# When the small index transfers of a graph layer are issued: a new timetable for 80 GpSimd DMAs

## The chip, the cores and the metric

One core of a Trainium2 chip runs the whole program. The metric is the device time of one execution in microseconds (us), lower is better. The engines are named as in the profile: PE is TensorE (PEld its weight loads), DVE is VectorE, ACT is ScalarE, POOL is GpSimd, SP is SyncE.

## The reference

A graph network of three layers over 20000 nodes with 512 features and 5000 edges, the edges sorted by destination, then a residual and a LayerNorm:

```python
def _sage_conv(h, src, dst, Wl, bl, Wr):
    msg = h[src]
    s = jax.ops.segment_sum(msg, dst, num_segments=N_NODES)
    cnt = jax.ops.segment_sum(jnp.ones((src.shape[0], 1), h.dtype), dst, num_segments=N_NODES)
    agg = s / jnp.maximum(cnt, 1.0)
    return agg @ Wl.T + bl + h @ Wr.T
...
for Wl, bl, Wr, g, b in params:          # three layers
    h = residual + _sage_conv(h, src, dst, Wl, bl, Wr)
    h = _layer_norm(h, g, b)
    h = _prelu(h, a_prelu)
    residual = h
...
x = _layernorm(x + h)
```

## The kernel before

**Tiles, units and slots.** The nodes are reordered into 157 tiles of 128 rows. The first 40 tiles (ET = 40) hold the nodes that have incoming edges, the other 117 the rest. Two tiles make a unit; a layer has 79 units (UL = 79), of which 20 are edge units. Every engine runs its own program over slots T = -1, 0, 1, ..., one slot a unit, three layers in a row; `Unit(T)` is the unit whose products PE makes in slot T. Units 0 to 19 of a layer are plain, and from then on the order is edge, plain, plain: the edge units are at T = 20, 23, 26, ..., 77 (`EDGE_AT`).

**What PE does in slot T.** It transposes the two tiles of unit T+1 (L371, `turn`), sums messages if unit T+1 is an edge unit (L383), and multiplies unit T by the layer's own weights in three passes of high and low halves (L390), for an edge unit also the mean of its messages by the second weight. In slots 1 to 14 of the first layer it also counts signs (L350, L351), three edge tiles a slot, from tiles that ACT writes (L535, L536).

**The chain around POOL.** After PE has finished unit T-1: DVE adds the bias (L783), ACT squares and sums (L504, L510, the tile `veps`), POOL takes the power -0.5 (L661, `root`, the tile `rstd`), DVE scales (L791, `normal`), POOL adds the shift (L667, `add_shift`, the tile `y`), ACT takes the part (L519), and two slots later DVE makes the PReLU (L796, `prelu`, reads two SBUF tiles) and SP stores. PE's products of unit T+1 wait for `normal` of unit T-1, since there are two `ps_z` buffers. ACT's sign tiles stand behind L519 in its queue.

**POOL's queue in slot T of the first layer**, strictly in this order: `root(T-1)`; two gathers of x for unit T+3 (L632); in an edge slot two gathers of messages for unit T+3 (L655); the index transfers of the table below (L708, L715); in slots 23 and 39 a small add to a weight (L621); `add_shift(T-1)`. In layers 2 and 3 there are no x gathers.

**The index transfers.** 40 gathers of 128 node numbers each (L708, `node_found`), one for each edge tile, in batches of 8; when a batch has landed, DVE turns it into `node_get` and `node_put` in slot `KNOWN_SLOT` (`find_edge_nodes`, L764 to L769: slots 16, 28, 40, 52, 64), four slots ahead of the first edge unit that needs it. And 40 scatters of slot numbers (L715, `slot_of_node`), one for each edge tile, of nodes already known; the second layer reads them from slot 93 on. Each is an indirect DMA of 4 bytes for each of 128 partitions, and each slot in which one is issued is written in the two lists `NODE_SLOT` and `PUT_SLOT`.

Of the kernel before, what the change touches and what calls it, by code (L numbers as in the profile page):

```python
# [28 lines left out]
def build_program(nc, x, wT, bl, g, b, a_prelu, ident_in, const_in, edge_cols_in, edge_last_in, edge_rows_in,  # L29
# [3 lines left out]
    ET = edge_cols_in.shape[2]  # L33
# [5 lines left out]
    edge_units = [(t, t + 1) for t in range(0, ET, 2)]  # L39
    plain_units = [tuple(range(t, min(t + 2, NT))) for t in range(ET, NT, 2)]  # L40
    UL = len(edge_units) + len(plain_units)
# [3 lines left out]
    LEAD = len(plain_units) - 2 * len(edge_units) + 1  # L45
# [7 lines left out]
    EDGE_AT = [l * UL + ORDER.index(tiles) for l in range(L) for tiles in edge_units]  # L53
# [30 lines left out]
    with ExitStack() as ctx:  # L84
# [119 lines left out]
        BATCH = 8  # L204
        BATCHES = -(-ET // BATCH)
        KNOWN_SLOT = [EDGE_AT[BATCH // 2 * b] - 4 for b in range(BATCHES)]

        EARLY, HALF = 18, 11
        NODE_SLOT = [2 + t if t < EARLY else EDGE_AT[(t - EARLY) // 2] + 1 + t % 2 for t in range(ET)]
        PLACES = EDGE_AT[1:HALF] + [T + i for T in EDGE_AT[HALF:len(edge_units)] for i in range(3)] + [UL, UL + 1, UL + 2]  # L210
        PUT_SLOT = PLACES[:ET]
        COUNT_SLOT = 0
        COUNTS_A_SLOT = 3
        TABLE_SLOT = COUNT_SLOT + 1 + -(-ET // COUNTS_A_SLOT)
        SRC_AHEAD = 6
        assert all(NODE_SLOT[t] < KNOWN_SLOT[t // BATCH] < PUT_SLOT[t] for t in range(ET)) and TABLE_SLOT + 3 < LEAD - 1 and PUT_SLOT[0] > TABLE_SLOT + 4
        assert len(PUT_SLOT) == ET and PUT_SLOT[-1] + 2 < EDGE_AT[len(edge_units)] - SRC_AHEAD


        ident_in_sem, const_in_sem = sem("ident_in_sem"), sem("const_in_sem")  # L220
# [394 lines left out]
        def gpsimd_program(pool):  # L615
# [74 lines left out]
            for T in range(-3, UNITS + 7):  # L690
# [13 lines left out]
                for t in range(ET):  # L704
                    if T == NODE_SLOT[t]:
                        if t == 0:
                            pool.wait_ge(node_stored, 16)
                        pool.indirect_dma_start(node_found[:, t:t + 1], None, node_dram,  # L708
                                                bass.IndirectOffsetOnAxis(rank_row[:, t:t + 1], 0)).then_inc(nodes_found[t // BATCH], 16)
                    if T == PUT_SLOT[t]:  # L710
                        if t == 0:
# [313 lines left out]
```

## Time and profile before

| | |
|---|---|
| time, median of 3 runs | 2123.23 us (2122.77 to 2123.59) |
| time of the profiled execution | 2123.23 us, span 2121.4 us |
| PE busy | 2040.8 us, 96% of the span |
| DVE busy | 1768.1 us, 83% |
| POOL busy | 1523.5 us, 72% |
| ACT busy | 1218.7 us, 57% |
| granted TensorE clock, mean | 0.985 |
| first layer | up to about 720 us |

The shares are means over three layers. POOL's share in the 40 slices of the span is eight tenths in the first layer (it has the x gathers there), five to six in the second, and seven to eight in the third. A slot's pitch is the distance of PE's first transposes (L371) of two slots in a row.

### The profile page before, as it was taken

The numbers are of one execution on the slowest core, as the hardware profiler recorded it, in microseconds if no ns is written. First come the engines' busy times: TensorE is split into PE (matmuls) and PEld (weight loads), VectorE is DVE, ScalarE is ACT, GpSimd is POOL, SyncE is SP. The second block draws the span as 40 slices with busy tenths as digits, with TensorE's granted clock in tenths as the row PEclk, the third lists the DMA queues.
The fourth block names the chain that finished last, engine by engine and source line by source line (L and its number), as shares of the span: only waits on it lengthen the run. The fifth ranks groups of instructions, "written<-read, shape, count | busy, mean of one in ns | idle before, by whom it ended". The sixth has DMA issues, their size and how long they took to land.

```text
span 2121.4 us, 30987 instructions
## 1 busy us (share of the span) xinstructions
PE 2040.8 (96%) x10302; PEld 1684.3 (79%) x10302; DVE 1768.1 (83%) x2603; ACT 1218.7 (57%) x2565; POOL 1523.5 (72%) x1198
## 2 busy tenths in 40 slices
PE   6998999999999999999999999999999999999992
PEld 4877888888888788888888888887788888888881
DVE  7868999999899788777777777789888999899992
ACT  3854544554444455444444444468887777777774
POOL 2888888888888656555555555468888888888886
PEclk8999999999999999999999999999999999999996
DMA  5557666666666545444444444355655555555542
GB/s 180 198 201 238 204 220 229 212 213 201 212 203 208 156 157 172 163 146 146 146 146 145 146 149 149 124 184 209 218 209 199 198 192 196 199 199 195 190 165 87
DMA packets 180942, 387.46 MB, mean 183 GB/s; under 512 B 20107, under 2 KB 20552, under 8 KB 180782
## 3 DMA queue, kind: packets, MB, share of 16 engines
q1 hardware_dynamic: 142222, 271.80, 37.2%
q0 software_dynamic: 38560, 113.67, 16.1%
q8 instruction: 83, 1.36, 0.3%
q14 instruction: 77, 0.63, 0.1%
HBM read 220.81 MB, written 164.79 MB: 182 GB/s over the span
## 4 chain that ended last, share of the span: by engine, by line
PE 76%; POOL 5%; DVE 3%; issue 2%; ACT 0%; POOLq 0%; ACTq 0%; DVEq 0%
PE ps_z L390 63%; PE ps_t L371 7%; PE ps_s L383 5%; POOL y L667 2%; POOL out L684 1%; PE ps_z L408 1%; POOL rstd L661 1%; DVE hout L796 1%; DVE o_sb L838 1%; POOL orstd L673 1%; DVE y L791 1%; DVE hT_lo L773 0%; DVE ps_z L783 0%; POOL omove L676 0%; DVE sumT L822 0%
## 5 line engine op out<-in xcount | busy, mean ns | idle before, releaser
L390 PE MATMUL ps_z<-w_hi,hT_hi 128*128 128x512 f32 x1884 | 763.0, 405 | 3.8 <-DVE y L791 3.8
L390 PE MATMUL ps_z<-w_lo,hT_hi 128*128 128x512 f32 x1884 | 746.6, 396 | 0.0
L390 PE MATMUL ps_z<-w_hi,hT_lo 128*128 128x512 f32 x1884 | 745.2, 396 | 0.0
L504 ACT ACTIVATE junk<-ps_z 128x512 f32<-128x512 f32 x471 | 280.1, 595 | 733.0 <-DVE ps_z L783 591.0
L667 POOL TENSOR_TENSOR y<-y,shift 128x1024 f32<-128x1024 f32 (+1 forms) x237 | 576.0, 2430 | 173.7 <-DVE y L791 170.4
L796 DVE SCALAR_TENSOR_TENSOR hout<-hout,slope_less,y 128x1024 f32<-128x1024 f32 (+1 forms) x237 | 455.9, 1924 | 3.5 <-ACT hout L519 3.5
L390 PEld LDWEIGHTS ps_z<-w_hi,hT_lo 128*128 128x128 f32 x1884 | 354.8, 188 | 85.7
L390 PEld LDWEIGHTS ps_z<-w_hi,hT_hi 128*128 128x128 f32 x1884 | 356.0, 189 | 77.3 <-issue 2.6
L390 PEld LDWEIGHTS ps_z<-w_lo,hT_hi 128*128 128x128 f32 x1884 | 355.6, 189 | 76.0
L661 POOL TENSOR_TENSOR rstd<-veps,minus_half 128x2 f32<-128x2 f32 (+1 forms) x237 | 261.4, 1103 | 205.0 <-ACT veps L510 204.3
L783 DVE TENSOR_TENSOR ps_z<-ps_z,bias_rows 128x512 f32<-128x512 f32 x314 | 213.5, 691 | 186.5 <-PE ps_z L390 172.0
L773 DVE TENSOR_TENSOR hT_lo<-ps_t,hT_hi 128x1024 fp32r<-128x1024 f32 (+1 forms) x237 | 286.7, 1210 | 86.6 <-ACT hT_hi L492 82.9
L791 DVE SCALAR_TENSOR_TENSOR y<-ps_z,rstd,gain 128x512 f32<-128x512 f32 x471 | 329.2, 738 | 32.9 <-POOL rstd L661 32.8
L519 ACT ACTIVATE hout<-y 128x1024 f32<-128x1024 f32 (+1 forms) x237 | 249.8, 1054 | 59.4 <-POOL y L667 56.5
L371 PEld LDWEIGHTS ps_t<-ident,hin 128*128 128x128 f32 x1884 | 220.6, 141 | 47.9 <-issue 18.0
L371 PE MATMUL ps_t<-ident,hin 128*128 128x128 f32 x1884 | 247.0, 274 | 11.4 <-DVE hT_lo L773 11.3
L492 ACT CAST hT_hi<-ps_t 128x1024 fp32r<-128x1024 f32 (+1 forms) x237 | 234.6, 990 | 20.2 <-PE ps_t L371 20.0
L684 POOL DMA_INDIRECT out<-o_sb,node_put x157 | 187.1, 1192 | 61.5 <-issue 60.9
L838 DVE SCALAR_TENSOR_TENSOR o_sb<-hout,o_sb 128x512 f32<-128x512 f32 x157 | 223.5, 1460 | 8.8
L632 POOL DMA_INDIRECT hin<-in_x,node_get x157 | 159.2, 1014 | 68.8 <-issue 34.4
L390 PE MATMUL ps_z<-w_hi,sT_hi 128*128 128x512 f32 x480 | 190.7, 397 | 4.3 <-DVE sT_lo L830 4.2
L390 PE MATMUL ps_z<-w_lo,sT_hi 128*128 128x512 f32 x480 | 189.9, 396 | 0.0
(133 smaller groups left out, 2210.7 us busy)
## 6 DMA issues: line engine op xcount, KB each, us to landing
h_scratch<-hout SPq DMA_DIRECT2D x156, 512.0 KB
hin<-h_scratch SPq DMA_DIRECT2D x156, 512.0 KB
x_by_slot<-hin SPq DMA_DIRECT2D x78, 512.0 KB
o_sb<-x_by_slot SPq DMA_DIRECT2D x78, 512.0 KB, 4.0
rowtab<-edge_row_table SPq DMA_DIRECT2D x60, 256.0 KB
stage<-in_WrT SPq DMA_DIRECT2D x3, 1024.0 KB
stage<-in_WlT SPq DMA_DIRECT2D x3, 1024.0 KB
hin<-in_x,node_get POOLq DMA_INDIRECT x157
```

The lines of the kernel that those rows point to most:

```text
L371: mm = pe.transpose(ps_t[:, j, k * P:(k + 1) * P], hin[u.r3][:, j, k * P:(k + 1) * P], ident[:])
L390: mm = pe.matmul(acc, a[:, k, :], ww[:, k, :], start=start, stop=stop and k == KC - 1 and a is a_lo)
L492: nc.scalar.copy(hT_hi[u.r2][:, 0:u.n].rearrange("p j k n -> p (j k n)"), ps_t[:, 0:u.n, :].rearrange("p j d -> p (j d)")).then_inc(high, 1)
L504: nc.scalar.activation(junk[j][:], ps_z[u.r2][:, j, :], ACT.Square, accum_out=ssq[u.r2][:, j:j + 1]).then_inc(squared, 1)
L519: nc.scalar.activation(hout[u.r3][:, 0:u.n, :], y[u.r2][:, 0:u.n, :], ACT.Relu, scale=-1.0).then_inc(parted, 1)
L661: nc.gpsimd.tensor_tensor(rstd[u.r2][:, 0:u.n], veps[u.r2][:, 0:u.n], minus_half[:, 0:u.n], ALU.pow).then_inc(rstd_done, 1)
L667: nc.gpsimd.tensor_tensor(y[u.r2][:, 0:u.n, :], y[u.r2][:, 0:u.n, :], moved, ALU.add).then_inc(shifted, 1)
L773: nc.vector.tensor_tensor(hT_lo[u.r2][:, 0:u.n].rearrange("p j k n -> p (j k n)"), ps_t[:, 0:u.n, :].rearrange("p j d -> p (j d)"), hT_hi[ ...
L783: nc.vector.tensor_tensor(acc, acc, bias_rows[:, u.l, :], ALU.add).then_inc(biased, 1)
L791: nc.vector.scalar_tensor_tensor(y[u.r2][:, j, :], ps_z[u.r2][:, j, :], rstd[u.r2][:, j:j + 1], gain[:, u.l, :], ALU.mult, ALU.mult).then_ ...
L796: nc.vector.scalar_tensor_tensor(hout[u.r3][:, 0:u.n, :], hout[u.r3][:, 0:u.n, :], slope_less[:, 0:1], y[u.r2][:, 0:u.n, :], ALU.mult, ALU ...
L838: nc.vector.scalar_tensor_tensor(o_sb[u.ring][:, j, :], hout[u.r3][:, j, :], 1.0, o_sb[u.ring][:, j, :], ALU.mult, ALU.add, accum_out=osum ...
```

## The change

Only two lists are written anew; no instruction is added or taken away.

```diff
-        EARLY, HALF = 18, 11
-        NODE_SLOT = [2 + t if t < EARLY else EDGE_AT[(t - EARLY) // 2] + 1 + t % 2 for t in range(ET)]
-        PLACES = EDGE_AT[1:HALF] + [T + i for T in EDGE_AT[HALF:len(edge_units)] for i in range(3)] + [UL, UL + 1, UL + 2]
-        PUT_SLOT = PLACES[:ET]
+        NODE_SLOT = [KNOWN_SLOT[0] - BATCH - 1 + t for t in range(BATCH)]
+        for batch in range(1, BATCHES):
+            beside = [T for T in EDGE_AT if KNOWN_SLOT[batch - 1] - 1 <= T < KNOWN_SLOT[batch] - 1]
+            NODE_SLOT += [beside[i * len(beside) // BATCH] for i in range(min(BATCH, ET - BATCH * batch))]
+        PUT_SLOT = [(EDGE_AT[:len(edge_units)] + [UL - 1])[t // 2 + 1] for t in range(ET)]
...
-        assert all(NODE_SLOT[t] < KNOWN_SLOT[t // BATCH] < PUT_SLOT[t] for t in range(ET)) and TABLE_SLOT + 3 < LEAD - 1 and PUT_SLOT[0] > TABLE_SLOT + 4
-        assert len(PUT_SLOT) == ET and PUT_SLOT[-1] + 2 < EDGE_AT[len(edge_units)] - SRC_AHEAD
+        assert NODE_SLOT[0] > 1 and TABLE_SLOT + 3 < LEAD - 1 and PUT_SLOT[0] > TABLE_SLOT + 4
+        assert PUT_SLOT[-1] + 2 < EDGE_AT[len(edge_units)] - SRC_AHEAD
```

The lists, worked out (edge slots are 20, 23, 26, ..., 77):

| | before | after |
|---|---|---|
| node gathers | one in each of slots 2 to 19; then one in each plain slot 21, 22, 24, 25, ... 51, 52 | one in each of slots 7 to 14; three in each of edge slots 20 and 23; two in each of edge slots 26 to 62 |
| slot scatters | one in each edge slot 23 to 50; then one in every slot 53 to 78, two in 79, one in 80 and 81 (40 in all) | two in each edge slot 23 to 77, two in 78 |
| index transfers in a group of three slots, 23 to 50 | 3: one, one, one | 4 (5 in slot 23): all in the edge slot |

## Rows read from the trace of the kernel before

**Rows 1.** The page, its part 1: busy time, share and instructions of each engine.
```profile
PE 2040.8 (96%) x10302; PEld 1684.3 (79%) x10302; DVE 1768.1 (83%) x2603; ACT 1218.7 (57%) x2565; POOL 1523.5 (72%) x1198
```

**Rows 2.** Timeline of PE: first transposes of slots 1, 7, 15, 18, 21, 23, 65.
```profile
45.73 1.03 PE L371 MATMUL ps_t<-ident,hin 128*128 128x128 f32 x8
...
87.37 1.06 PE L371 MATMUL ps_t<-ident,hin 128*128 128x128 f32 x8
...
147.52 1.03 PE L371 MATMUL ps_t<-ident,hin 128*128 128x128 f32 x8
...
174.26 1.78 PE L371 MATMUL ps_t<-ident,hin 128*128 128x128 f32 x8 [2.99 <-DVE hT_lo L773]
...
204.60 1.04 PE L371 MATMUL ps_t<-ident,hin 128*128 128x128 f32 x8
...
219.33 0.93 PE L371 MATMUL ps_t<-ident,hin 128*128 128x128 f32 x7
...
598.32 0.93 PE L371 MATMUL ps_t<-ident,hin 128*128 128x128 f32 x7
```

**Rows 3.** Stretches: us, busy of each engine, granted clock, DMA share, GB/s.
```profile
147.50:219.30 71.80, 64.15 (x315) 52.29 (x314) 60.30 (x85) 31.16 (x60) 61.54 (x48) 0.98 0.68 231
219.30:598.30 379.00, 376.84 (x1905) 311.86 (x1904) 346.30 (x485) 185.45 (x370) 320.79 (x247) 1.00 0.64 213
...
176.00:178.00 2.00, 2.00 (x7) 1.56 (x6) 2.00 (x7) 0.69 (x2) 1.48 (x2) 0.54 0.74 190
```

**Rows 4.** Timeline of POOL, slot 1 (two rows) and slot 11.
```profile
47.76 0.72 POOL L661 TENSOR_TENSOR rstd<-veps,minus_half 128x2 f32<-128x2 f32 x1 [6.30 <-ACT veps L510]
...
51.24 2.38 POOL L667 TENSOR_TENSOR y<-y,shift 128x1024 f32<-128x1024 f32 x1 [0.28 <-DVE y L791]
...
124.28 0.72 POOL L661 TENSOR_TENSOR rstd<-veps,minus_half 128x2 f32<-128x2 f32 x1
...
127.77 1.89 POOL L708 DMA_INDIRECT node_found<-node_of_rank,rank_row  x1 [0.30 <-issue]
...
132.06 0.72 POOL L661 TENSOR_TENSOR rstd<-veps,minus_half 128x2 f32<-128x2 f32 x1
```

**Rows 5.** Timeline of ACT, PE, DVE and POOL, slots 9 and 10.
```profile
108.83 1.06 ACT L519 ACTIVATE hout<-y 128x1024 f32<-128x1024 f32 x1 [2.51 <-POOL y L667]
...
111.77 0.24 PE L350 MATMUL ps_s<-sumT,ones_short 128*128 128x158 bf16 x1 [0.30 <-ACT sumT L536]
...
112.02 1.27 DVE L796 SCALAR_TENSOR_TENSOR hout<-hout,slope_less,y 128x1024 f32<-128x1024 f32 x1
...
112.24 1.89 POOL L708 DMA_INDIRECT node_found<-node_of_rank,rank_row  x1 [0.30 <-issue]
```

**Rows 6.** Timeline of DVE, slots 16 and 20.
```profile
167.10 3.00 DVE L768 TENSOR_SCALAR node_get<-offs 128x8 int32<-128x8 f32 x1
...
194.53 3.64 DVE L796 SCALAR_TENSOR_TENSOR hout<-hout,slope_less,y 128x1024 f32<-128x1024 f32 x1
```

**Rows 7.** Timeline of POOL: `root` at the start of slots 29, 35, 47, 48.
```profile
279.86 1.24 POOL L661 TENSOR_TENSOR rstd<-veps,minus_half 128x2 f32<-128x2 f32 x1 [2.78 <-ACT veps L510]
...
332.95 1.00 POOL L661 TENSOR_TENSOR rstd<-veps,minus_half 128x2 f32<-128x2 f32 x1 [1.27 <-ACT veps L510]
...
440.57 1.70 POOL L661 TENSOR_TENSOR rstd<-veps,minus_half 128x2 f32<-128x2 f32 x1
...
451.38 1.73 POOL L661 TENSOR_TENSOR rstd<-veps,minus_half 128x2 f32<-128x2 f32 x1
```

**Rows 8.** Waits of POOL from 219.3 to 598.3: us, times, longest.
```profile
POOL rstd L661 <- ACT veps L510: 15.5, 12, 2.8
```

**Rows 9.** Groups by line of POOL from 219.3 to 598.3 us.
```profile
L715 POOL DMA_INDIRECT slot_of_node<-slot_int,node_put x22 | 22.3, 1013 | 6.7 <-issue 6.7
L708 POOL DMA_INDIRECT node_found<-node_of_rank,rank_row x21 | 19.9, 949 | 6.4 <-issue 6.4
```

**Rows 10.** DMA issues of the whole span: the last number is us from issue to landing.
```profile
node_found<-node_of_rank,rank_row POOLq DMA_INDIRECT x40, 3.6
```

## The prediction

> **What bounds the kernel now.** I read the page's busy shares first. PE is at 96% and POOL at 72% [rows 1], but that is a mean over three layers, and the 80 moved transfers all lie in the first layer, so only that layer's stages count. Three stages matter there, and they are seen by the distance of PE's first transposes.
>
> Slots 1 to 6: six slots take 87.37 - 45.73 = 41.64 us, 6.94 each [rows 2]. PE is never idle there; this is PE's own pitch with the sign counts. Slots 7 to 14: eight slots take 147.52 - 87.37 = 60.15 us, 7.52 each, so something other than PE holds them. The timeline of POOL names it: in slot 11 POOL goes from `root` to `root` in 132.06 - 124.28 = 7.78 us without waiting for anything, and the node gather is 1.89 of it [rows 4]. PE feels it through ACT: L519 waits 2.51 us for POOL's `y`, the sign tiles stand behind L519, and PE's count waits for them [rows 5]. In slot 1, which has no index transfer, POOL needs from `root` to the end of `y` 51.24 + 2.38 - 47.76 = 5.86 us [rows 4], less than PE's pitch.
>
> Slots 15 to 20: 204.60 - 147.52 = 57.08 us. In the stretch 147.5 to 219.3 PE is busy 64.15 of 71.80 us, so 7.65 us are idle, and the granted clock falls to 0.54 after a stall of 2.99 us [rows 2, 3]. Half speed is 1.2 of 2.4 GHz. Behind these stalls DVE instructions stand for 3 us and more that have little to do: a 128x8 `node_get` took 3.00, a `prelu` 3.64 [rows 6], each beside POOL's `y` addition.
>
> Slots 23 to 64, 42 slots: 598.32 - 219.33 = 378.99 us, PE busy 376.84, clock 1.00 [rows 2, 3]. PE bounds this stage, but POOL is close behind: all that it waits for ACT is 15.5 us in 12 waits [rows 8]. The rest, 379.0 - 15.5 = 363.5 us, is work and the gaps between its instructions.
>
> **The change, part by part.**
>
> *Early part, slots 2 to 20.* Before, 18 node gathers fall in slots 2 to 19; after, 8 in slots 7 to 14 and three in slot 20. With a gather a slot POOL needs 7.78 against PE's 6.94, so it falls behind 0.84 us a slot. The rows show how long that is free: gathers began in slot 2 and PE lost nothing until slot 7, a cushion of five slots. Then slots 7 to 14 lost 60.15 - 8 x 6.94 = 4.6 us. After, the gathers begin in slot 7, the cushion lasts through slot 11, and three slots at 0.84 or less are lost: 1 to 2.5. Gain 2 to 4, I take 3.5, since the split of the first weight no longer falls among the slots where POOL lags.
>
> In slots 15 to 19 five gathers leave POOL (1.25 to 2.19 us each with the gap of 0.30), just where POOL is furthest behind. `y` starts and ends earlier, so the 3.00 us of `node_get` shrink, the message gathers of slot 17 come out sooner, and `prelu` of slot 20 no longer stands behind a late `y`. What is to be had is 7.65 us of idle time and about 1.7 us of half clock (some 3.8 us at 0.55): 9.3. The table work and `find_edge_nodes` of slots 15 and 16 stay in DVE's queue, so I leave 3.3 us of it: gain 6, with 3 and 8 as ends. Early part: -9.5 us, from -5 to -12.
>
> *Middle part, slots 23 to 64.* Before, 20 node gathers and 22 scatters; after, 29 and 28. POOL gets 15 more: 9 at 0.949 + 0.30 = 1.25 and 6 at 1.013 + 0.30 = 1.31 [rows 9], 11.3 + 7.9 = 19.2 us. 363.5 + 19.2 = 382.7 us is already more than the 379.0 that the stage took, so POOL becomes its bound. Two things come on top. The 12 waits were what kept POOL and DVE apart: `root` after a wait took 1.00, without one 1.70 to 1.73 [rows 7], because the port that DVE's `prelu` holds is then wanted by POOL. Nine waits vanish: 9 x 0.7 = 6.3. Three waits of 2.8 us follow the known slots (such as the one of slot 29 [rows 7]); there the chain through DVE is late by itself, and POOL finds `veps` missing still: I keep 2 of 2.8, 6 us. Sum 395.0, less 1.5 by which POOL may end the stage further behind than it began it: 393.5, or +14.5 against 379.0.
>
> The order inside a group of three slots makes it no better. The edge slot carries four or five transfers ahead of `add_shift`: before, slot 47 took 451.38 - 440.57 = 10.81 [rows 7]; with one more scatter and two node gathers 10.81 + 1.31 + 2.50 = 14.6, while PE gives an edge slot about 12.1. What queues behind them is `y` of that slot and `root` of the next, so `normal` on DVE, the products of the unit after and ACT's part. The two plain slots take 7.8 - 1.25 = 6.6 each: 27.8 a group, against 378.99 / 14 = 27.07 for PE with its stalls. Slot 23 with five transfers and the weight add costs some 17 us and throws POOL about 5 us behind at once, past any cushion.
>
> Ends of this part: low, all waits and collisions swallowed and the 3.7 us left over hidden in the lag: 0. High, every added DMA at 1.89 + 0.30 [rows 4], 32.9 us, and the three waits kept: 363.5 + 32.9 + 8.4 - 379.0 = 25.8, of which 20 is as far as I go, since the few such rows are all one meeting with `prelu` a slot.
>
> *Slots 65 to 81.* Before three scatters a group, after two, and none behind slot 78. PE bounds the groups either way; the turn of the layer hangs on the chain through `veps`. I take 0, at most -1.
>
> *Waits for the gathers.* The last gathers of a batch are issued in slot 26, 38, 50 or 62 and used in 28, 40, 52, 64. That is over 12 us even with POOL behind, and a landing takes 3.6 [rows 10]: 0. The scatters end in slot 78, the second layer reads from 93: 0. SP's queue is not touched; x gathers for unit T+3 have two slots to land.
>
> Sum: -9.5 + 14.5 = +5.0 on the profiled execution, whose own time of 2123.23 us is the median: 2128.2.
>
> **A rule weighed.** The row first: `prelu` began at 112.02 and ran 1.27; the node gather beginning at 112.24 took 1.89 where the mean is 0.949 [rows 5, 9], so a DMA issue loses about 0.94 to `prelu`. The Trainium skill (SBUF — State Buffer, Who interferes with whom) says that a VectorE instruction with two SBUF inputs contends with a GpSimd instruction that reads SBUF, not with one that only writes it, and infers that descriptor generation needs the write side. By it a `prelu` that meets a run of index transfers costs POOL nothing. The trace disagrees with it in that row.
>
> **The rivals.**
>
> *Faster: the meetings become free.* After the change POOL is inside a run of up to eight DMAs when `prelu` of the next slot comes. If the issue of a DMA doesn't lose its microsecond there (many of the 21 took 0.95 [rows 9]), one meeting a group costs nothing: 14 x 0.94 = 13 us less, and POOL's work falls to 393.5 - 13 = 380.5, +1.5. Then -9.5 + 1.5 = -8: 2115 (2112 to 2119). For it: the mean of 949 ns. Against it: 1.89 in slot 11 and slot 9. It decides if fewer than five of the 14 meetings are paid. It is the rule's result above.
>
> *They cancel.* Middle part at 5 to 13: the waits after the known slots go into POOL's lag (6 less) or half of the collisions don't come. 2119 to 2127.4, middle 2123.
>
> *Slower still: x arrives late.* With POOL 6 us and more behind, x gathers of plain slots are issued that much later, and PE's transposes wait for them. 14 groups by 1 us more: 2140. Against it: two slots of distance.
>
> *The change doesn't do what it says in the early part*: the loss of slots 15 to 20 is DVE's table work alone, gain 5 in place of 9.5: 2133, inside the forecast's range.
>
> **Chances.** 0.2% (4.2 us) is what a measurement here can tell. Forecast (2127.5 to 2136) 0.46, late x 0.05, cancel 0.27, free meetings 0.22. So slower 0.51, same 0.28, faster 0.21. The range goes to where about one in ten is left on each side: 2114.5 to 2137; the forecast's own range is 2127.5 to 2136.
>
> **What would show it.** Slots 7 to 14 in about 57 us in place of 60.15; first transposes of slot 21 at about 195 in place of 204.60; no clock at 0.54 near slot 18. From slot 23 on `root` with almost no wait for `veps`, edge slots of POOL at 14 to 15 us, and 42 slots in about 393 us in place of 379. PE idle waits on `normal` (L791) or `hT_lo` in slots after edge slots. Wrong if POOL's waits in the middle stay above 10 us, if the early part is not earlier, or if gathers issued in runs cost another price than single ones.

## The result, and the profile after

The kernel after takes 2155.97 us (median of 4 runs, 2155.31 to 2156.57), the kernel before beside it on the same chip 2123.0 us. The ratio is 1.0155, 95% interval 1.0138 to 1.0173: 33 us slower. The forecast was 2128.2 in a range of 2114.5 to 2137: the direction came true, the size was 6.6 times as large. The execution that was traced took 2152.8 us, so its stages explain 29.6 us and not 33; where the others spent 3 us more is not known. PE, DVE and ACT run the same instructions in the same order in both kernels; only POOL's order differs.

The page of after, part 1, which answers to [rows 1] (span 2151.0 us against 2121.4):

```profile
PE 2044.9 (95%) x10302; PEld 1685.6 (78%) x10302; DVE 1733.8 (81%) x2603; ACT 1217.9 (57%) x2565; POOL 1501.9 (70%) x1198
```

This line says little. POOL and DVE are each less busy than before, PE has 4 us more, and the kernel is 30 us longer. So most of the time went into waits, and the stages have to be read one by one. PE's first transposes of slots 1, 7, 15, 21, 23 and 65 are at 44.35, 85.90, 142.13, 198.54, 213.30 and 627.93 us; taken as in [rows 2] they give:

| slots | before, us | after, us | difference | forecast |
|---|---|---|---|---|
| up to slot 1 | 45.73 | 44.35 | -1.4 | 0 |
| 1 to 6 | 41.64 | 41.55 | -0.1 | 0 |
| 7 to 14 | 60.15 | 56.23 | -3.9 | -3.5 |
| 15 to 20 | 57.08 | 56.41 | -0.7 | -6 |
| 21 and 22 | 14.73 | 14.76 | 0.0 | 0 |
| 23 to 64 | 378.99 | 414.63 | +35.6 | +14.5 |
| 65 to 80 | 139.93 | 139.10 | -0.8 | 0 |

The start up to slot 1 varied from 44.35 to 46.33 us over all the kernels of this study, whatever their lists, so nothing is read from it. The stage that decides is slots 23 to 64. Its stretches in after (us, busy time of PE, PEld, DVE, ACT, POOL, granted clock, DMA share, GB/s), which answer to [rows 3]:

```profile
142.10:213.30 71.20, 63.89 (x315) 51.91 (x314) 60.67 (x85) 31.21 (x60) 55.67 (x45) 0.98 0.69 230
213.30:627.90 414.60, 385.02 (x1905) 315.52 (x1904) 320.75 (x480) 184.83 (x370) 319.59 (x261) 0.99 0.61 194
```

In the second row PE is idle for 414.6 - 385.0 = 29.6 us, where it was idle for 2.2 before, and busy for 8.2 us more with the same 1905 instructions. In three stretches of 3.4 us (from 244.2, 394.4 and 425.1 us) the granted clock is 0.50, each at one of the stage's seven stalls of 2.3 to 2.5 us, while the other four have none; half speed for 10.2 us can account for at most 5.1 of the 8.2. The rest is not explained: the kernel after_w, told below, is busy 3.6 us more than before in this stage at a granted clock of 1.00. POOL's busy time is 319.59 against 320.79 before, although it has 14 more instructions here. So it was not filled up. The waits of the same stretch, with us in total, times and longest, show it:

```profile
ACT hout L519 <- POOL y L667: 64.3, 22, 5.4
DVE y L791 <- POOL rstd L661: 51.9, 14, 4.8
POOL rstd L661 <- ACT veps L510: 41.6, 20, 2.9
...
PE ps_t L371 <- DVE hT_lo L773: 20.9, 13, 2.5
```

POOL's wait for `veps` was 15.5 us before [rows 8]. The forecast had it nearly vanish; it rose to 41.6. And `normal` (L791), which had waited 3.8 us for POOL's `rstd` before, waits 51.9 us in 14 waits, one for each group of three slots. Both engines wait for each other more. That is what a chain looks like whose links come late, not one with a full engine in it. Of POOL's 20 waits 14 stand at the head of an edge slot (1.4 to 2.8 us each): by then POOL has caught up, in every group. The other six, of 2.9 us, stand in slots 25, 28, 34, 43, 49 and 52.

One group, slots 56 to 58, shows the links. POOL in edge slot 56 and in slots 57 and 58 (start, us, engine, line, operation, what it waited):

```profile
549.88 0.89 POOL L661 TENSOR_TENSOR rstd<-veps,minus_half 128x2 f32<-128x2 f32 x1 [1.37 <-ACT veps L510]
...
556.20 1.01 POOL L715 DMA_INDIRECT slot_of_node<-slot_int,node_put  x1 [0.30 <-issue]
...
560.18 0.98 POOL L708 DMA_INDIRECT node_found<-node_of_rank,rank_row  x1 [0.30 <-issue]
561.17 2.42 POOL L667 TENSOR_TENSOR y<-y,shift 128x1024 f32<-128x1024 f32 x1
563.52 0.73 POOL L661 TENSOR_TENSOR rstd<-veps,minus_half 128x2 f32<-128x2 f32 x1
...
569.10 1.70 POOL L661 TENSOR_TENSOR rstd<-veps,minus_half 128x2 f32<-128x2 f32 x1
```

From `root` to the end of `y` POOL needs 561.17 + 2.42 - 549.88 = 13.7 us, and the next `root`, that of unit 56, comes behind it at 563.52. PE had finished unit 56 at 556.94 (the transposes of slot 57), and ACT's `veps` was ready at 558.89, so `rstd` is 4.6 us later than it could be. DVE and PE meanwhile:

```profile
564.29 1.41 DVE L791 SCALAR_TENSOR_TENSOR y<-ps_z,rstd,gain 128x512 f32<-128x512 f32 x2 [3.25 <-POOL rstd L661]
565.62 1.29 DVE L783 TENSOR_TENSOR ps_z<-ps_z,bias_rows 128x512 f32<-128x512 f32 x2
566.82 3.41 DVE L796 SCALAR_TENSOR_TENSOR hout<-hout,slope_less,y 128x1024 f32<-128x1024 f32 x1
570.15 1.11 DVE L822 SCALAR_TENSOR_TENSOR sumT<-over,sumT,ps_s 128x128 f32<-128x128 f32 x4
571.18 1.21 DVE L773 TENSOR_TENSOR hT_lo<-ps_t,hT_hi 128x1024 fp32r<-128x1024 f32 x1
```
```profile
572.54 1.06 PE L371 MATMUL ps_t<-ident,hin 128*128 128x128 f32 x8 [0.62 <-DVE hT_lo L773]
```

DVE's queue is in order. It stands 3.25 us in front of `normal`, and everything behind is that much late: the bias of unit 57 (L783), which PE had finished at 563.42, the `prelu`, which in this slot now falls beside POOL's next `y` (566.74 us) and takes 3.41 in place of 1.27 [rows 5], the sums, and `hT_lo` (L773), for which PE's transposes wait. Slot 58 takes 9.12 us where it took 8.27. POOL's own lag is gone by the next edge slot, but PE's loss stays.

Over the whole middle stage `prelu` is not caught more often but less. First before, then after:

```profile
L796 DVE SCALAR_TENSOR_TENSOR hout<-hout,slope_less,y 128x1024 f32<-128x1024 f32 x42 | 115.0, 2739 | 0.0
```
```profile
L796 DVE SCALAR_TENSOR_TENSOR hout<-hout,slope_less,y 128x1024 f32<-128x1024 f32 x42 | 73.4, 1747 | 0.0
```

29 of the 42 took over 2 us before, and 8 take it after; that alone makes DVE's work 41.6 us less. Before, the kernel ran at PE's pace with them. So a long instruction of DVE is not a loss in itself: here it costs when it stands behind a late `normal`.

### The profile page after: what moved, and what is told of

Same layout as the page of the kernel before. It is cut to its first block, busy times and chain, and to the rows that moved or that the text cites. A ratio compares the mean times of both kernels' runs of the same rounds, so it can differ in the third digit from the quotient of the medians.

```text
span 2151.0 us, 30987 instructions
## 1 busy us (share of the span) xinstructions
PE 2044.9 (95%) x10302; PEld 1685.6 (78%) x10302; DVE 1733.8 (81%) x2603; ACT 1217.9 (57%) x2565; POOL 1501.9 (70%) x1198
## 4 chain that ended last, share of the span: by engine, by line
PE 61%; POOL 5%; DVE 2%; issue 2%; ACT 1%; POOLq 0%; ACTq 0%; DVEq 0%
PE ps_z L390 50%; PE ps_t L371 6%; PE ps_s L383 4%; POOL y L667 2%; POOL out L684 1%; PE ps_z L408 1%; POOL rstd L661 1%; DVE o_sb L838 1%; POOL orstd L673 1%; DVE y L791 0%; DVE hout L796 0%; DVE hT_lo L773 0%; POOL omove L676 0%; ACT hT_hi L492 0%; DVE ps_z L783 0%
## 5 line engine op out<-in xcount | busy, mean ns | idle before, releaser
L390 PE MATMUL ps_z<-w_hi,hT_hi 128*128 128x512 f32 x1884 | 763.2, 405 | 10.7 <-DVE y L791 10.7
L390 PEld LDWEIGHTS ps_z<-w_hi,hT_hi 128*128 128x128 f32 x1884 | 356.6, 189 | 85.0 <-issue 10.2
L661 POOL TENSOR_TENSOR rstd<-veps,minus_half 128x2 f32<-128x2 f32 (+1 forms) x237 | 239.5, 1011 | 243.5 <-ACT veps L510 243.0
L796 DVE SCALAR_TENSOR_TENSOR hout<-hout,slope_less,y 128x1024 f32<-128x1024 f32 (+1 forms) x237 | 402.7, 1699 | 3.6 <-ACT hout L519 3.6
L791 DVE SCALAR_TENSOR_TENSOR y<-ps_z,rstd,gain 128x512 f32<-128x512 f32 x471 | 329.8, 741 | 75.7 <-POOL rstd L661 75.5
L773 DVE TENSOR_TENSOR hT_lo<-ps_t,hT_hi 128x1024 fp32r<-128x1024 f32 (+1 forms) x237 | 287.4, 1213 | 103.4 <-ACT hT_hi L492 94.7
L783 DVE TENSOR_TENSOR ps_z<-ps_z,bias_rows 128x512 f32<-128x512 f32 x314 | 213.8, 693 | 189.4 <-PE ps_z L390 162.8
L632 POOL DMA_INDIRECT hin<-in_x,node_get x157 | 155.8, 993 | 67.8 <-issue 31.8
```

The lines of the kernel that those rows point to most:

```text
L390: mm = pe.matmul(acc, a[:, k, :], ww[:, k, :], start=start, stop=stop and k == KC - 1 and a is a_lo)
L661: nc.gpsimd.tensor_tensor(rstd[u.r2][:, 0:u.n], veps[u.r2][:, 0:u.n], minus_half[:, 0:u.n], ALU.pow).then_inc(rstd_done, 1)
L773: nc.vector.tensor_tensor(hT_lo[u.r2][:, 0:u.n].rearrange("p j k n -> p (j k n)"), ps_t[:, 0:u.n, :].rearrange("p j d -> p (j d)"), hT_hi[ ...
L783: nc.vector.tensor_tensor(acc, acc, bias_rows[:, u.l, :], ALU.add).then_inc(biased, 1)
L791: nc.vector.scalar_tensor_tensor(y[u.r2][:, j, :], ps_z[u.r2][:, j, :], rstd[u.r2][:, j:j + 1], gain[:, u.l, :], ALU.mult, ALU.mult).then_ ...
L796: nc.vector.scalar_tensor_tensor(hout[u.r3][:, 0:u.n, :], hout[u.r3][:, 0:u.n, :], slope_less[:, 0:1], y[u.r2][:, 0:u.n, :], ALU.mult, ALU ...
```

## The experiments

All were run with the kernel before beside them on the same chip. Of the middle stage, slots 23 to 64, each is told by the distance of PE's first transposes, as above. The undisturbed pace there is 26.85 us for a group of an edge and two plain slots, 14 groups.

**The two lists alone.** *The scatters alone* (the kernel before with the `PUT_SLOT` of after):

```diff
-        PLACES = EDGE_AT[1:HALF] + [T + i for T in EDGE_AT[HALF:len(edge_units)] for i in range(3)] + [UL, UL + 1, UL + 2]
-        PUT_SLOT = PLACES[:ET]
+        PUT_SLOT = [(EDGE_AT[:len(edge_units)] + [UL - 1])[t // 2 + 1] for t in range(ET)]
```

> The node gathers as before, the scatters by the new list (two in each edge slot 23 to 77). Theory A (what costs is the run of transfers that stands in an edge slot ahead of add_shift and of the root of the edge unit): one more transfer in an edge slot makes POOL's edge slot about 12.3 instead of 11 us, PE's is 12.1, so it costs little: 2121 to 2128 us. Theory B (what costs is the number of transfers that POOL gets in slots 23 to 64): 6 more, 7.9 us, on a stage where POOL waited 15.5 us: 2123 us. The two theories don't differ much here; the run says how much of the loss is the nodes'.

Measured: 2134.11 us, ratio 1.0054 (1.0037 to 1.0071). The middle stage takes 390.61 us, +11.6, for six transfers more. `normal` waits 26.7 us for `rstd` in it. Both theories put the time lower (at most 2128 us): a miss for both.

*The gathers alone* (the kernel after with the `PUT_SLOT` of before):

```diff
-        PUT_SLOT = [(EDGE_AT[:len(edge_units)] + [UL - 1])[t // 2 + 1] for t in range(ET)]
+        HALF = 11
+        PLACES = EDGE_AT[1:HALF] + [T + i for T in EDGE_AT[HALF:len(edge_units)] for i in range(3)] + [UL, UL + 1, UL + 2]
+        PUT_SLOT = PLACES[:ET]
```

> The node gathers by the new list, the scatters as before. The early part is that of the changed kernel, some 5 to 6 us earlier than before. Theory A: an edge slot has three transfers ahead of add_shift up to slot 50 and beyond, 13.6 us against PE's 12.1, so the root of the edge unit is late by more than in puts_only: 2128 to 2145 us. Theory B: 9 more transfers in slots 23 to 64, 11.3 us, which fit into the 15.5 us that POOL waited: 2117 to 2120 us.

Measured: 2145.23 us, 1.0103 (1.0086 to 1.012). The middle stage takes 402.38, +23.4, and slots 65 to 80 take 5.0 more: slot 65 alone has a pitch of 17.09 us, with 2.97 idle and the clock down behind it. 11.6 + 23.4 = 35.0 of the 35.6: in the middle stage the two lists add up. The theory of the number put the gathers alone at 2117 to 2120 us and falls; the other one ended at 2145 us, and the result is at its edge. That six scatters alone cost 11.6 us, 1.9 each where one takes 1.013 + 0.30 [rows 9], already speaks against a price by the piece.

**The same number in other slots.** *after_spread* keeps two gathers and two scatters a group, but puts the gathers into plain slots, two ahead of each edge slot (26 lie in the middle stage in place of 29, since of the second batch three more fall ahead of it):

```diff
-        NODE_SLOT = [KNOWN_SLOT[0] - BATCH - 1 + t for t in range(BATCH)]
-        for batch in range(1, BATCHES):
-            beside = [T for T in EDGE_AT if KNOWN_SLOT[batch - 1] - 1 <= T < KNOWN_SLOT[batch] - 1]
-            NODE_SLOT += [beside[i * len(beside) // BATCH] for i in range(min(BATCH, ET - BATCH * batch))]
+        NODE_SLOT = [KNOWN_SLOT[0] - BATCH - 1 + t for t in range(BATCH)] + [18, 19, 21, 21, 22, 22, 24, 25]
+        NODE_SLOT += [T - 2 + i for T in EDGE_AT[3:15] for i in range(2)]
```

> The changed kernel, but the node gathers of each edge slot are issued in the two plain slots ahead of it, one each. The number of transfers in a group of three slots stays at four. Theory A: the late root is gone, the time falls to 2118 to 2128 us. Theory B: nothing changes, 2150 us or more.

Measured: 2134.08 us, 1.0055 (1.0039 to 1.0072); the middle stage 395.30 us, so 19.3 of the 35.6 us are gone, and POOL's wait for `veps` is 13.5 us in place of 41.6. The result lies between the two theories. The place of the gathers is worth about half of the loss; a little of it is due to the three gathers fewer.

*count4* goes one step further: of the two scatters of a group one stays in the edge slot, as before the change, and one goes to the slot behind it. Four transfers a group, as in after. The edit is shown against after_spread.

```diff
-        PUT_SLOT = [(EDGE_AT[:len(edge_units)] + [UL - 1])[t // 2 + 1] for t in range(ET)]
+        PUT_SLOT = [T + i for T in (EDGE_AT[:len(edge_units)] + [UL - 1])[1:] for i in range(2)]
```

> Four transfers in each group of three slots, as in the changed kernel, but one in the edge slot (a scatter), two in the first plain slot (scatter and node gather) and one in the second (a node gather). The edge slot is as long for POOL as in the kernel before. Theory A (a late root of the edge unit, behind a run of transfers in the edge slot): 2118 to 2126 us, clearly less than the 2134 us of the spread run with two scatters in the edge slot. Theory B (the number per group): 2134 us or more, as in the spread run.

Measured: 2130.71 us, 1.0041 (1.0026 to 1.0056); the middle stage 392.11. Less came back than was expected (2118 to 2126 us), and the groups say why. The groups that begin in slots 44, 47, 50, 56 and 59 take 26.85 to 27.04 us with four transfers each: the number alone costs nothing there. Most of what is left sits in four: 29.74 in the group of slot 26, and 29.28, 31.71 and 30.80 in those of slots 29, 41 and 53, behind the slots in which DVE works out the found nodes. In after_spread the group of slot 41 takes 32.40 and those of slots 23 and 26 30.65 and 28.44; the last two take 27.67 and 27.71 in spread15, told below, which has no doubled gathers in slots 21 and 22, so these are a part of it. So the theory that four transfers a group are too many for POOL falls, and a new cost shows: single bad slots, with a stall of PE of 2.2 to 2.9 us and, in two of the three of count4, half clock behind it.

The waits of the middle stage of after_spread and of count4 show how much lateness is free (`normal` is at L789 there, the lines being two fewer):

```profile
DVE y L789 <- POOL rstd L659: 43.4, 20, 4.9
```
```profile
DVE y L789 <- POOL rstd L659: 31.8, 16, 3.7
```

That is 43.4 and 31.8 us against 51.9 in after, with less than half the loss. Single waits of 1.8 to 2.0 us cost nothing: the groups of slots 44 and 47 of count4 hold one of 1.8 each at 26.85 us, the group of slot 44 in after_spread two of 2.0 and 1.8 at 26.82. In after nearly all of them are 3 us and more. So it is how late one `root` comes that costs, not the sum of the waits.

**Which of the two is late.** In the edge slot both `y` and the next `root` come late. *shift_first* moves POOL's `add_shift`, and with it the small add to a weight of slots 23 and 39, ahead of the index transfers, so that `y` is early and `root` stays as late:

```diff
+                for w in W_DIAG:
+                    if T == W_SLOT[w] - 1:
+                        add_diagonal(w)
+                if last.exists:
+                    add_shift(last)
...
-                for w in W_DIAG:
-                    if T == W_SLOT[w] - 1:
-                        add_diagonal(w)
-                if last.exists:
-                    add_shift(last)
```

> The changed kernel's lists, but in POOL's slot the index transfers stand behind add_shift instead of ahead of it. The root of the next unit is as late as before, y of the last one is early. Theory A1 (the late root and with it normal on VectorE is what costs): 2150 to 2156 us, no change. Theory A2 (the late y costs, by ScalarE's part and VectorE's prelu behind it): 2125 to 2135 us. Theory B: 2156 us.

Measured: 2154.32 us, 1.0149 (1.0132 to 1.0166). POOL in the same group as above (the scatters are at L720 and the gathers at L713 there):

```profile
545.93 0.89 POOL L661 TENSOR_TENSOR rstd<-veps,minus_half 128x2 f32<-128x2 f32 x1 [1.37 <-ACT veps L510]
...
551.96 2.40 POOL L667 TENSOR_TENSOR y<-y,shift 128x1024 f32<-128x1024 f32 x1
554.53 1.82 POOL L720 DMA_INDIRECT slot_of_node<-slot_int,node_put  x1 [0.17 <-issue]
...
559.24 0.98 POOL L713 DMA_INDIRECT node_found<-node_of_rank,rank_row  x1 [0.30 <-issue]
560.23 0.74 POOL L661 TENSOR_TENSOR rstd<-veps,minus_half 128x2 f32<-128x2 f32 x1
```

`y` begins 551.96 - 545.93 = 6.0 us behind the `root` of the slot before it, in place of 561.17 - 549.88 = 11.3. ACT's wait for `y` falls from 64.3 to 4.3 us. And the kernel gains next to nothing, since `normal` waits 59.4 us for `rstd`. `root` follows `root` after 560.23 - 545.93 = 14.30 us here, after 563.52 - 549.88 = 13.64 in after: 0.66 later, most of it in the scatter that takes 1.82. The groups of slots 56 to 62, which have nothing else in them, take 28.36 us against 27.70: 0.66 more, with `y` 5 us earlier. So in such a group the late `root` costs the time, and the late `y` does not. In slots 24 to 51 a late `y` has a price, by way of the weight splits below.

*nodes_next* moves the gathers of every edge slot into the plain slot behind it, with the scatters left where they are:

```diff
-            NODE_SLOT += [beside[i * len(beside) // BATCH] for i in range(min(BATCH, ET - BATCH * batch))]
+            NODE_SLOT += [beside[i * len(beside) // BATCH] + 1 for i in range(min(BATCH, ET - BATCH * batch))]
```

> The changed kernel with the node gathers of every edge slot issued one slot later, so that they stand behind the root of the edge unit instead of ahead of it; the number per group and all else stay. Theory A (the late root of the edge unit): the edge slot is as in puts_only, slots 23 to 64 fall from 414.6 us to 385 to 400. Rival C (a run of transfers costs wherever it stands): 410 us or more. A batch ends one slot ahead of the slot that needs it, which may cost up to 3 us in each of slots 28, 40, 52, 64.

*all_next* moves the scatters there too, so that the edge slot carries no index transfer at all and the slot behind it carries four:

```diff
-        PUT_SLOT = [(EDGE_AT[:len(edge_units)] + [UL - 1])[t // 2 + 1] for t in range(ET)]
+        PUT_SLOT = [(EDGE_AT[:len(edge_units)] + [UL - 1])[t // 2 + 1] + 1 for t in range(ET)]
```

> All four transfers of a group stand in the first plain slot, where PE needs 6.48 us and POOL then about 11. Theory A, put as lateness against PE (the loss depends on when root comes after PE's products, not on which slot the run stands in): the root of the first plain unit is now as late as that of the edge unit was, and slots 23 to 64 take 405 to 425 us. Rival D (edge slots alone are sensitive, because of the message work of VectorE): 385 to 395 us.

Measured: 2148.44 us, 1.012 (1.0103 to 1.0136), and 2151.03, 1.0136 (1.012 to 1.0153); the middle stages 407.57 and 407.49 us. Only 7 of the 35.6 us come back in either. For nodes_next that is short of what the late `root` theory gave (385 to 400), and just under the rival's 410; for all_next it lies within 405 to 425, the value for a loss that depends on how late `root` comes and not on the slot. So the edge slot is no special place: the run of four costs much the same a slot later, where the next unit's `root` stands behind it. And a run of no more than two is not enough by itself, since nodes_next has two and two. In the groups of slots 56 to 62, with no split and no found node in them, nodes_next takes 27.41 to 27.43 us, all_next 27.48 to 27.50, after 27.70 and count4 26.85. The rest of the price moves to another wait: PE's products of the messages wait for DVE's `sT_lo` (L830). DVE and PE of nodes_next behind slot 40:

```profile
389.93 1.41 DVE L791 SCALAR_TENSOR_TENSOR y<-ps_z,rstd,gain 128x512 f32<-128x512 f32 x2 [4.70 <-POOL rstd L661]
391.70 3.64 DVE L757 SCALAR_TENSOR_TENSOR w_lo<-stage,w_neg,w_hi 128x512 fp32r<-128x512 f32 x1 [0.36 <-ACT w_hi L478]
...
399.78 1.29 DVE L830 TENSOR_TENSOR sT_lo<-sumT,sT_hi 128x512 fp32r<-128x512 f32 x2
```
```profile
400.52 0.80 PE L390 MATMUL ps_z<-w_hi,sT_hi 128*128 128x512 f32 x1 [3.86 <-DVE sT_lo L830]
```

4.70 us in front of `normal` and 2.9 more in `w_lo` put `sT_lo` behind PE, PE stalls for 3.86 us, and its next matmul takes 0.80 in place of 0.40: half clock. That group takes 34.58 us.

**The weight splits.** In slots 24 to 27, 32 to 35, 40 to 43 and 48 to 51 ACT and DVE also split the later layers' weights into halves (`w_hi` L478, `w_lo` L757). The forecast had nothing on them but the small add of slot 23. *after_w* is the kernel after with those splits moved out of the middle stage (one to slots 68 to 71, three to the second layer), and with them POOL's small add to a weight (L621) of slots 23 and 39:

```diff
-        W_SLOT = {1: 3, 2: 24, 3: 32, 4: 40, 5: 48}
+        W_SLOT = {1: 3, 2: 68, 3: 84, 4: 104, 5: 124}
```

> The changed kernel with the splits of weights 2 to 5 moved out of slots 24 to 51: they start in slots 68, 84, 104, 124. Theory P (when the root is late, VectorE's w_lo, which reads two SBUF tiles and stands ahead of the bias additions, is caught behind POOL's y: 3.60 instead of 0.74 us): the groups of slots 23 to 52 fall to the 27.7 us of the groups 56 to 64, so 12 to 20 us are won: 2136 to 2144 us. Rival Q (only the late root itself counts): at most 3 us, 2153 us or more.

*before_w* is the same line in the kernel before.

> The control for the run above: the kernel before with the same move of the weight splits. In it w_lo runs in 0.74 us and is in nobody's way: 2120 to 2125 us by either theory.

Measured: 2134.91 us, 1.0059 (1.0044 to 1.0074), for after_w, and 2118.34, 0.9983 (0.9973 to 0.9992), for before_w. The middle stages take 394.01 and 375.95. So the splits with their small adds are worth 20.6 us of the middle stage in after, and 3.0 before. `w_lo` in the middle stage of after:

```profile
L757 DVE SCALAR_TENSOR_TENSOR w_lo<-stage,w_neg,w_hi 128x512 fp32r<-128x512 f32 x16 | 29.1, 1818 | 2.3 <-ACT w_hi L478 1.9 <-issue 0.4
```

1818 ns is a mean over 16, of 736 before. They fall into two kinds: ten take 0.74 us, six take 3.60 to 3.63. The six are in slots 25, 28, 34, 43, 49 and 52, the slots of POOL's six waits of 2.9 us. One of the long ones, with POOL's work beside it and what came of it:

```profile
324.71 1.41 DVE L791 SCALAR_TENSOR_TENSOR y<-ps_z,rstd,gain 128x512 f32<-128x512 f32 x2 [3.24 <-POOL rstd L661]
...
326.50 3.60 DVE L757 SCALAR_TENSOR_TENSOR w_lo<-stage,w_neg,w_hi 128x512 fp32r<-128x512 f32 x1 [0.38 <-ACT w_hi L478]
327.16 2.38 POOL L667 TENSOR_TENSOR y<-y,shift 128x1024 f32<-128x1024 f32 x1
...
330.03 1.28 DVE L783 TENSOR_TENSOR ps_z<-ps_z,bias_rows 128x512 f32<-128x512 f32 x2
...
332.44 0.71 POOL L661 TENSOR_TENSOR rstd<-veps,minus_half 128x2 f32<-128x2 f32 x1 [2.90 <-ACT veps L510]
...
334.81 1.06 PE L371 MATMUL ps_t<-ident,hin 128*128 128x128 f32 x8 [2.48 <-DVE hT_lo L773]
335.90 0.74 DVE L757 SCALAR_TENSOR_TENSOR w_lo<-stage,w_neg,w_hi 128x512 fp32r<-128x512 f32 x1
336.07 2.86 POOL L667 TENSOR_TENSOR y<-y,shift 128x1024 f32<-128x1024 f32 x1 [0.45 <-DVE y L791]
```

The split, late by the wait in front of it, lies beside POOL's `y` and ends only behind it; the bias of the next unit stands behind the split; its `veps` is missing when POOL asks for it; PE waits 2.48 us. `w_lo` reads two SBUF tiles, as `y` does. The Trainium skill (SBUF — State Buffer, Who interferes with whom) says that such a pair contends for a shared port, and that the one issued second waits until the first has finished. The row agrees in that the two end together within 0.6 us of each other (330.10 and 329.54); the split began first by the record and still ended last, so the order of the claim isn't seen in it. The last two lines agree in full: the split at 335.90 begins 0.17 ahead of `y`, keeps its 0.74 us, and `y` takes 2.86 in place of 2.38. What sets the six apart is what POOL did when they began: it was at the x gather directly ahead of `y`. Splits that began beside a transfer with another one behind it took 0.74.

In after_w 11 of the 14 groups take 27.67 to 27.72 us, which is 0.85 over the pace, and three take 29.75 to 29.78: those of slots 29, 41 and 53, behind the slots in which DVE works out the found nodes. In before_w all 14 take 26.85. So the lists alone, with the splits away, cost 0.85 us in a group that has nothing else, even in that of slot 23 with its five transfers, 11.9 over 14 of them, and 2.05 more where DVE has the found nodes, 6.2 over three: 18.1, which is 394.0 - 375.9.

*shift_first_w* has both edits, `add_shift` early and the splits away:

> The run with add_shift ahead of the index transfers, with the weight splits moved to slots 68, 84, 104, 124. In the run without the move w_lo was not caught (0.741 us each) and slots 23 to 64 took 412.3 us all the same. Theory P (a split costs by being caught behind y): the move wins little here, slots 23 to 64 at 408 us or more. Theory R (with a late root VectorE and ScalarE have no time to spare in the plain slots, so the split's own 0.74 us on VectorE and 1.5 us on ScalarE are paid in full): 390 to 398 us, 2132 to 2140 in all.

Measured: 2143.49 us, 1.0102 (1.0085 to 1.0119); middle stage 401.66, where shift_first took 412.31. Neither of the two theories' ranges (408 or more, 390 to 398) holds it. In shift_first all 16 `w_lo` are short (744 ns the median, 751 the longest), and moving them away still brings 10.7 us. So the splits cost something without being caught; whether by their time on DVE, their time on ACT or the small adds is not shown. In after they brought 20.6. It is likely that the other ten come from those that are caught beside `y`, but shift_first differs from after in more than that, and the share is not shown.

**Towards a version that beats both.** *spread15* is after_spread with two of the gathers in slots 15 and 16, as before the change (the edit is shown against after_spread):

```diff
-        NODE_SLOT = [KNOWN_SLOT[0] - BATCH - 1 + t for t in range(BATCH)] + [18, 19, 21, 21, 22, 22, 24, 25]
+        NODE_SLOT = [KNOWN_SLOT[0] - BATCH - 1 + t for t in range(BATCH)] + [15, 16, 18, 19, 21, 22, 24, 25]
```

> The spread run with two node gathers moved from slots 21 and 22 (where it issues two a slot) to slots 15 and 16. Theory T (in slot 15 an index transfer keeps y behind the small table instruction L949 on VectorE, which otherwise runs into y and takes 3.04 us): slots 15 to 18 take less than 27.7 us, 26 to 27; and slots 23 to 26, which lost 3.8 us after the doubled gathers, go back to 27 to 28: 2128 to 2131 us in all. Rival (fewer transfers in slots 15 and 16 are always better): slots 15 to 18 take longer, 28 to 30 us, and the time is 2132 us or more.

Measured: 2129.62 us, 1.0033 (1.0022 to 1.0043). Slots 15 to 17 take 26.74 us, as before the change, where after and after_spread take 27.71 and 27.74; the middle stage takes 391.43. More work for POOL made slots 15 to 17 shorter. The row of DVE in slot 15, in after and in spread15 (there at L947):

```profile
152.65 3.04 DVE L949 TENSOR_SCALAR table<-const,total 128x157 f32<-128x157 f32 x1
```
```profile
153.19 0.29 DVE L947 TENSOR_SCALAR table<-const,total 128x157 f32<-128x157 f32 x1
```

It is the same instruction. In after POOL's `y` begins at 153.17 and the table stands 3.04 us; in spread15 the gather holds `y` back to 154.94, and the table is through in 0.29, as before the change (0.29 at 158.05).

*eased* thins the early gathers out instead of moving them late, keeps one transfer in each slot of the middle stage, and puts the other scatters behind it, in slots 80 to 90 (its lists stand in place of those of after):

```diff
+        NODE_SLOT = [2, 3, 5, 6, 8, 9, 11, 12, 15, 16, 18, 19, 21, 22, 24, 25]
+        NODE_SLOT += [T - 2 + i for T in EDGE_AT[3:15] for i in range(2)]
+        PUT_SLOT = EDGE_AT[1:len(edge_units)] + [UL + 1 + i // 2 for i in range(21)]
```

> A timetable drawn from the runs: node gathers two slots on, one off in slots 2 to 12, then 15, 16, 18, 19, then one in each plain slot 21 to 61; one scatter in each edge slot 23 to 77, the other 21 in slots 80 to 90, two each, where POOL has no x gathers. The early part should keep the 4 to 6 us that the changed kernel won up to slot 21, and slots 23 to 64 stay at the 379 us of the kernel before: 2115 to 2120 us by theory A. By theory B (the number of transfers) the middle is lighter than before and the time is the same or lower, 2113 to 2118 us. Wrong if the early gain needs slots 2 to 6 empty: 2122 us.

*eased_w* is that with the weight splits moved as in after_w.

> The eased timetable with the weight splits moved as in the control run. If the two gains are of different slots, they add: 9.7 us (timetable) and 4.3 us (splits): 2107 to 2111 us. If the gain of the splits was in the slots that the timetable eases too, 2112 us.

Measured: 2112.92 us, 0.9958 (0.9944 to 0.9971), and 2110.57, 0.994 (0.9927 to 0.9954). Both beat both kernels. The first came out faster than its theories allowed (2113 to 2120 us), the second within the range for gains that add (2107 to 2111). The stretches of eased from slot 15 to 22 and from 23 to 64:

```profile
143.38:210.89 67.51, 63.34 (x314) 51.99 (x315) 63.02 (x86) 30.02 (x59) 57.79 (x44) 0.97 0.73 244
210.89:589.68 378.79, 376.79 (x1905) 311.89 (x1904) 345.05 (x486) 185.68 (x373) 319.54 (x246) 1.00 0.65 213
```

The second is the row of before in [rows 3] over again (379.00, 376.84). Most of the gain, 8.3 of 9.7 us, comes from slots 1 to 20: 150.58 us against 158.87, of which slots 7 to 14 give 3.8, 15 to 17 2.7 and 18 to 20 1.6. In eased_w all 14 middle groups take 26.85.

## Why the prediction was right or wrong

**Direction right, size wrong, and the step that failed is the middle part.** It added 15 transfers to POOL's work, added up work and gaps to 382.7 us, and held POOL to be the bound of the stage: +14.5. Measured was +35.6. Three things in that step failed.

- *The bound.* A sum of an engine's work gives the length of a stage only if the engine never waits. The forecast let POOL's waits for `veps` go into its lag; they rose from 15.5 to 41.6 us, because POOL stood at the head of every edge slot again and waited. Six of the waits, of 2.9 us, follow a caught split: what POOL asked for had been made late through DVE, which is in order, behind its own late `rstd`. count4 shows the difference: the same four transfers a group, and groups at 26.85.
- *The order inside a group.* The forecast worked out the edge slot about right, 14.6 us against PE's 12.1 (13.7 measured in slot 56), named `normal` as what stands behind it, and then said that the order makes it no better. after_spread, with four transfers a group too and three fewer in all, is 19.3 us better by the order. The 1 to 2 us by which POOL overruns the edge slot were to be paid back in the plain slots. POOL does pay them back, but PE does not get them: DVE can bear a wait of 2.0 us in front of `normal` and not one of 3 us, and what goes beyond is passed on to the bias, the `prelu` and `hT_lo`.
- *A cost that was left out.* The weight splits of slots 24 to 51 don't stand in the forecast, a term put at nothing without a reason. In the late chain they cost 20.6 us. The late `veps` of slot 29 was put down to the found nodes, and that holds: in before_w POOL still waits 2.8 us there, at 26.85 us a group.

The waits of POOL in the middle stage of before_w:

```profile
POOL rstd L661 <- ACT veps L510: 19.7, 22, 2.8
```

They are more than the 15.5 us of the kernel before, and the stage is 3.0 us shorter. So the sum of POOL's waits is no measure of the loss either way.

With the splits away the lists alone cost 18.1 us in this stage, near the 14.5 of the forecast. That is chance: 14.5 came from an engine without time to wait, and with the splits away POOL waited for `veps` 14 times.

**Nine collisions at 0.7 us**: the mean of an added transfer did grow, scatters from 1013 to 1096 ns and gathers from 949 to 1041 [rows 9], which is 5.0 us over 28 and 29 of them. That is near the 6.3 that was put down for `root`, by another way, and so luck. In shift_first 14 scatters lie beside a `prelu` and take 1.82 us, the other 14 take 1.00; by the rule that was weighed all would have taken the same. But in the middle stage of before 12 transfers lie beside a `prelu` too and keep their 0.95 and 1.01 us, so what makes a meeting dear stays open.

**Slots 7 to 14: right.** 56.23 us against about 57; PE loses time in two slots (12 and 13, pitches of 7.19 and 7.76) where three were forecast.

**Slots 15 to 20: wrong.** 0.7 us gained in place of 6; the transposes of slot 21 are at 198.54, not 195. The forecast took POOL's lag to be the cause of the stalls, so that less lag had to be less stall. What counts is which instruction of DVE lies beside POOL's `y`. Before the change it was `node_get` of slot 16 for 3.00 us [rows 6]; after, `y` of slot 15 begins 153.17 - 142.13 = 11.0 us behind the slot's transposes where it had been 159.81 - 147.52 = 12.3, and so catches the table, which had just been through, for 3.04; PE is idle 3.47 us in one piece ahead of slot 17's transposes. In slots 18 to 20 there is a gain of 1.6, in 15 to 17 a loss of 1.0. spread15 undoes the loss by giving POOL a gather more. The rival "DVE's table work alone" had the better number, but not the cause: the table work is short where nothing lies beside it.

**Late x, waits for gathers, turn of the layer**: no wait of PE for an x gather or of DVE for a found node stands among the waits of the middle stage, as forecast; slots 65 to 80 took 0.8 us less, within the -1 that was allowed. The early part in all gave -4.7, just outside its near end of -5.

**The signs that were named.** "POOL's waits in the middle stay above 10 us" was named as what would prove the forecast wrong. They were at 41.6, and the forecast was wrong; but before_w, with 19.7 and no loss at all, shows that the sign alone would not have proved it.

**What stays open.** How the 20.6 us of the splits divide between their own time, their meetings with `y` and the small adds that move with them. Why after_spread and count4 stay 8 us and more above the kernel before was read from single groups (doubled gathers in slots 21 and 22, the groups behind the found nodes), not taken apart. And 3 of the 8.2 us by which PE is busier stay without a cause.

## What to carry to other kernels

Where engines hand a tile round in a ring and each queue is in order, ask of every inserted instruction what stands behind it on its engine and whether that engine's successor has slack in that very slot; the sum of an engine's work over a stage only tells that it could fit, not that it will. Spread small transfers one to a slot; a run of four ahead of the link that others wait for cost 35.6 us over a stage here, 17.5 of them by way of the weight splits that stood in the same slots; four a group as one, two and one cost nothing in several groups, two and two 0.6 us a group. And a large POOL operation that moves by a few us catches another instruction of DVE: look at both ends of the move, since less lag made slots 15 to 17 longer and one gather more made them shorter.

## What the runs showed of the hardware that was not expected

- A DVE operation of 0.29 us (128x157) took 3.04 us, and `w_lo` (128x512) 3.60 to 3.64 in place of 0.74, each begun beside a POOL transfer with the 2.4 us addition directly behind it. The excess, 2.75 to 2.9 us, is above the whole duration of that addition, for the large operation as for the small one.
- A stall of PE can be paid twice, and need not be. The matmul behind the 3.86 us stall of nodes_next ran 0.80 us where 0.40 is the mean, and slot 65 of nodes_only lost 5.0 us by 2.97 idle ones: its pitch was 17.09, where an edge slot takes 12.1. But the stall of 3.47 us ahead of slot 17 has a granted clock of 0.50 behind it in after (162.4 to 165.6 us) and one of 1.00 in after_w and in after_spread, where it is as long.
- Moving the 16 weight splits out of the middle stage, where they had looked nearly free (0.74 us each, PE idle 2.2 us in the whole stage), gave the kernel before 0.17% (0.9983, 0.9973 to 0.9992).
